# Reordering the instruction streams of a fused cross-attention and mixture-of-experts kernel

**Profiler page.** One profiled execution on the slowest core, in us unless ns is written; L12 is line 12 of the kernel. 1 busy time (PEld: TensorE's weight loads), 2 busy tenths in 40 slices (PEclk: granted clock), 3 DMA queues, 4 the chain that ended last, 5 costly groups with the idle time before them and its releaser, 6 DMA issues. The chain is left out here.

```text
span 406.3 us, 6935 instructions
## 1 busy us (share of the span) xinstructions
PE 307.5 (76%) x1677; PEld 243.5 (60%) x1678; DVE 226.2 (56%) x740; ACT 159.2 (39%) x367; POOL 169.8 (42%) x233
## 2 busy tenths in 40 slices
PE   1569799798798798798798899323999898989500
PEld 0336477576576576576576677312898787878400
DVE  4454545774664664664655724461677676767313
ACT  1415436354354344344345442110445454545200
POOL 3851404437337437328328251561143333334313
PEclk9857779799599689689689956855899999999855
DMA  6800400304003103103003000001111121111054
GB/s 170 245 5 0 120 0 12 110 0 118 29 2 106 39 0 111 34 0 106 8 1 106 9 28 0 14 26 42 29 49 54 46 64 41 55 45 46 15 164 147
DMA packets 24026, 22.32 MB, mean 55 GB/s; under 512 B 7354, under 2 KB 20532, under 8 KB 24000
## 3 DMA queue, kind: packets, MB, share of 16 engines
q1 hardware_dynamic: 21344, 16.72, 14.5%
q0 software_dynamic: 2656, 5.30, 4.3%
HBM read 15.66 MB, written 6.80 MB: 55 GB/s over the span
## 5 line engine op out<-in xcount | busy, mean ns | idle before, releaser
L568 POOL DMA_INDIRECT results<-kvq x39 | 38.3, 983 | 74.1 <-DVE kvq L911 74.1
L969 ACT ACTIVATE prob<-sm,negmax 128x768 f32<-128x768 f32 x32 | 30.0, 936 | 99.8 <-DVE negmax L653 99.8
L1169 PEld LDWEIGHTS O_ps<-kvq,pT 128*128 128x128 f32 x384 | 55.0, 226 | 13.2 <-issue 12.8
L1169 PE MATMUL O_ps<-kvq,pT 128*128 128x64 f32 x384 | 59.8, 316 | 0.4 <-ACT pT L978 0.4
L653 DVE CUSTOM_DVE_ANT_0 sm<-S_ps,mbias,nrq 128x768 f32<-128x768 f32 x32 | 32.5, 1015 | 30.5 <-PE S_ps L1147 21.5
L1146 PE MATMUL S_ps<-kT,qT 64*128 64x512 f32 x64 | 44.0, 773 | 0.9 <-DVE kT L623 0.9
L1155 PE MATMUL Ta<-eye,prob 128*128 128x128 f32 x96 | 21.6, 348 | 24.7 <-ACT prob L969 24.7
L478 POOL DMA_INDIRECT sorted_rows<-rows_out,pos x32 | 32.2, 1007 | 14.4 <-issue 7.2
L1074 ACT ACTIVATE pT<-S_ps 128x342 f32<-128x342 f32 x39 | 17.8, 457 | 51.7 <-PE Ta L1280 36.5
L1299 PE MATMUL O_ps<-w_parts,hT_hi 115*128 x117 | 33.4, 354 | 4.0 <-DVE kvq L911 2.8
L1155 PEld LDWEIGHTS Ta<-eye,prob 128*128 128x128 f32 x96 | 15.3, 180 | 30.2 <-ACT prob L969 26.9
(11 more groups left out here) (183 smaller groups left out, 729.3 us busy)
## 6 DMA issues: line engine op xcount, KB each, us to landing
w_in<-in_w SPq DMA_DIRECT2D x8, 342.0 KB
w_last<-in_w_last SPq DMA_DIRECT2D x8, 342.0 KB
kvq<-sorted_rows SPq DMA_DIRECT2D x39, 65.0 KB, 1.8
cs<-in_ctx SPq DMA_DIRECT2D x8, 192.0 KB, 4.5
w_in<-in_w SPq DMA_DIRECT2D x8, 172.5 KB
kvq<-results SPq DMA_DIRECT2D x2, 640.0 KB, 5.0
sorted_rows<-pad_row POOLq DMA_DIRECT2D x8, 130.0 KB, 5.0
xs<-in_x SPq DMA_DIRECT2D x8, 128.0 KB, 3.6
```

The lines of the kernel that those rows point to most:

```text
L568: nc.gpsimd.indirect_dma_start(out=results[:, :], out_offset=bass.IndirectOffsetOnAxis(ap=xt[q].bitcast(U32)[:, D + 1:ROW], axis=0), in_=y ...
L969: nc.scalar.activation(prob[q][:], sm[q][:], ACT.Exp, bias=negmax[:, q:q + 1], scale=-1.0, accum_out=den[:, u:u + 1]).then_inc(prob_ready, 1)
L1169: ins = nc.tensor.matmul(O_ps[:, u * DH:(u + 1) * DH], pT[q][:, j * P:(j + 1) * P], kvq[par(b)][:, j, D + h * DH:D + (h + 1) * DH], start= ...
```

**Old kernel.**

| | before |
|---|---|
| time, median of 3 runs (lowest, highest) | 411.44 us (410.81, 412.7) |
| the profiled execution, its own time | 408.14 us |
| its span in the profile | 406.3 us |
| busy: TensorE matmuls | 307.5 us (76%) |
| busy: TensorE weight loads | 243.5 us (60%) |
| busy: VectorE | 226.2 us (56%) |
| busy: GpSimd | 169.8 us (42%) |
| busy: ScalarE | 159.2 us (39%) |
| granted TensorE clock, mean | 0.825 |

**Task.**

```python
xn = layernorm(ctx, ...); ln = layernorm(_layernorm(x), ...)
q = ln @ Wq.T
kv = concatenate([xn @ Wkv.T, ln @ Wlkv.T], axis=1)
qn = rmsnorm(q, qn_g) * SCALE            # rmsnorm per head
kn = rmsnorm(k, kn_g)
attn = softmax(where(mask, qn @ kn^T, -max))
x = x + (attn @ v) @ Wo.T + bo
xs = _layernorm(x)
dist = sqrt(max(|xs|^2 + |centroid|^2 - 2 xs @ centroid.T, 1e-12))
w, sel = top_k(dist, 2); w = softmax(w)
for e in range(8):
    h = silu(xs @ Wg[e] + bg[e]) * (xs @ W1[e] + b1[e])
    out = out + we[:, e:e + 1] * (h @ W2[e] + b2[e])
return x + out
```

**Modification.** Only the order of calls differs; no instruction is added or taken out. In VectorE's body, the third maximum of a batch (unit 2) goes to right behind the split, the fourth ahead of the second scaling of the keys, and the next batch's first ahead of the top two. The normalised rows and context of the batch two ahead (xz, cn) move back to behind step 7 of the preparation, and centring to the end of the body. GpSimd takes both powers for the key norms, then the power for the residual's layer norm, and then those of the batch two ahead. TensorE puts the last unit's transposes ahead of a transpose of the routing, the next batch's first scores and two preparation steps ahead of the matmuls of the routing. ScalarE and VectorE each swap a pair of calls ahead of the first body.

```diff
--- before.py
+++ after.py
@@ -501,14 +501,13 @@
             n, m, f = after(b, 1), after(b, -1), after(b, 2)
             if not last:
                 pool_rms(p, n, 0)
+                pool_rms(p, n, 1)
+            if not first:
+                pool_rstd3(p, m)
             if ahead:
                 pool_rstd1(p, f)
-            if not last:
-                pool_rms(p, n, 1)
-            if ahead:
                 pool_xb(p, f)
             if not first:
-                pool_rstd3(p, m)
                 pool_router(p, m)
                 pool_weights(p, m)
             if last:
@@ -768,37 +767,36 @@
             if not last:
                 dve_ss(v, n, 0)
             dve_split(v, b)
+            dve_max(v, b, 2)
             if not last:
                 dve_keys(v, n, 0)
-            if ahead:
-                dve_xz(v, f)
-            if not last:
                 dve_ss(v, n, 1)
-            dve_max(v, b, 2)
-            if ahead:
-                dve_cn(v, f)
             dve_den(v, b, 0)
             dve_o(v, b, 0)
             if not first:
                 dve_x2(v, m)
+            dve_max(v, b, 3)
             if not last:
                 dve_keys(v, n, 1)
-            dve_max(v, b, 3)
             if not first:
                 dve_xf(v, m)
             if not last:
                 dve_prep(v, n, 7)
-                dve_centre(v, n)
+            if ahead:
+                dve_xz(v, f)
+                dve_cn(v, f)
+            if not last:
+                dve_max(v, n, 0)
             if not first:
                 dve_top(v, m)
-            if not last:
-                dve_max(v, n, 0)
             dve_den(v, b, 1)
             dve_o(v, b, 1)
+            if ahead:
+                dve_prep(v, f, 1)
             if not first:
                 dve_place(v, m)
-            if ahead:
-                dve_prep(v, f, 1)
+            if not last:
+                dve_centre(v, n)
 
         @block.vector
         def _(v):
@@ -827,8 +825,8 @@
             dve_xz(v, 1)
             dve_cn(v, 1)
             dve_max(v, 0, 0)
+            dve_prep(v, 1, 1)
             dve_centre(v, 0)
-            dve_prep(v, 1, 1)
             dve_body(v, 0, first=True)
             with v.Fori(0, 2) as i:
                 dve_body(v, (i, 1, 2))
@@ -1053,8 +1051,8 @@
             act_mask(s, 1)
             s.wait_ge(gqk_done, 1)
             act_prep(s, 0, 6)
+            act_prep(s, 1, 0)
             act_exp(s, 0, 0)
-            act_prep(s, 1, 0)
             act_prep(s, 1, 2)
             act_body(s, 0, first=True)
             with s.Fori(0, 2) as i:
@@ -1221,19 +1219,22 @@
             pe_pv(t_, b, 2)
             if not last:
                 pe_prep(t_, n, 7)
+            pe_pT(t_, b, 3)
             if not first:
                 pe_post(t_, m, 2)
-            pe_pT(t_, b, 3)
+            if not last:
+                pe_scores(t_, n, 0)
             if not first:
                 pe_post(t_, m, 3)
-            if not last:
-                pe_scores(t_, n, 0)
             pe_pv(t_, b, 3)
+            if ahead:
+                pe_prep(t_, f, 0)
+                pe_prep(t_, f, 1)
             if not first:
                 pe_post(t_, m, 4)
             if ahead:
-                for step in range(4):
-                    pe_prep(t_, f, step)
+                pe_prep(t_, f, 2)
+                pe_prep(t_, f, 3)
 
         @block.tensor
         def _(t_):
```

**Forecast.** The attention stage was taken as paced by a loop through the engines, none full. Per middle batch 4.1 + 1.5 - 0.3 = 5.3 us, 27 us over five, plus 5 us: 411.4 - 32 = 379 us, range 367 to 393 us.

**Effect.** Change in run time: -11.6%.

| | before | after |
|---|---|---|
| time, median of 4 runs each (lowest, highest) | 411.12 us (408.05, 412.7) | 362.62 us (362.05, 364.63) |
| ratio, 95% interval | | 0.8837 (0.8775 to 0.8899) |
| the profiled execution, its own time | 408.14 us | 362.69 us |
| its span | 406.3 us | 360.5 us |
| granted clock, mean | 0.825 | 0.881 |

The kernel is 48.5 us faster.

What follows compares the result with a forecast made beforehand.

Steps and rivals of the forecast that it cites:

- The wait: Attention stage, each batch's third maximum: starts 4.3 us late behind GpSimd waits, nearly all on the path; gain 4.1 us per batch.
- The half clock: TensorE behind its 4.07 us idle time: most of the slow clock goes too, an estimated 1.5 us per batch.
- The second maximum: Next batch's second maximum on VectorE now stands behind top, o copy, placing, centring and stats: 0.3 us per batch taken off.
- The other orders: GpSimd's key powers first bring second key norms earlier, so kT and next scores should not become the new wait: nothing counted.
- Where the sum applied: Five full middle batches gain 27 us, first and seventh 5 us together, the last batch and the expert stage nothing.
- The other side: Norms two batches ahead wait for GpSimd's last power, top holds TensorE: 6 us lost per batch, 416 us; slower 0.04.

**Why the prediction was wrong.**

The main cause of the measured 48.5 us is that VectorE no longer holds up the maxima of a batch, the third above all, behind waits for GpSimd, so that TensorE neither idles 4.07 us for it nor runs at half clock for 10.2 us behind the idle time. In a middle batch the period fell by 8.3 us, from 30.6 to 22.3 us. With the order of before and TensorE's idle time merely filled with 34 transposes that nothing reads, the kernel took 386.03 us, and a batch 26.3 us at full clock: 4.3 us are the clock, 4.0 us are the wait and the rest of the order. The third maximum's move is not enough by itself: alone it brought 21.5 us (389.75 us), and with all of the change but this move the kernel took 380.98 us.

- *The wait.* The prediction said that the third maximum starts 4.3 us late and that nearly all of it lies on the path, 4.1 us. Right: from the second to the third maximum it went from 9.6 to 5.3 us, and TensorE's 4.07 us of idle time ahead of the transposes went with it.
- *The half clock, the step that failed.* It was sized at 1.5 us per batch, with no working; the only rows beside it were one pair of scores matmuls, 0.95 us slower behind the idle time. It measured 4.3 us: the stretches from the third to the fourth maximum and from there to the next batch fell from 6.6 and 7.6 us to 4.7 and 5.3 us by the filling alone. In the kernel before the clock stood at 0.5 from about 164.9 to 175.1 us, 10.2 us for one idle time, and TensorE was busy for 9.99 us of it. What the estimate left out is the stretch up to where the clock came back. The mean clock in the batch's own row, 0.84 over 30.3 us, holds it: at two levels of 0.5 and 1 that is 2 x 0.16 x 30.3 = 9.7 us at half clock. The Trainium skill (TensorE: Matmul & The Clock Gate, HAM oscillation) describes a loop whose recurring wait makes TensorE start each round at the low level; this trace agrees, with one such fall to 0.5 in each middle batch of before.
- *The second maximum.* The prediction took off 0.3 us since this maximum stands behind more of VectorE's work. It measured 0.5 us (6.7 to 7.2 us).
- *The other orders, taken as nothing.* With the third maximum left late and the idle time filled they are nearly that, the stretches behind it being 4.7 and 5.3 us there and 4.7 and 5.1 us after. Once it is moved they are not. With the third maximum moved alone (389.75 us) the clock still fell, in one batch for 13.5 us behind two idle times of 0.57 and 0.94 us. And with two such idle times filled as well (384.76 us), VectorE's wait of 2.24 us for GpSimd's rstd held the fourth maximum, so that a batch took 25.9 us at full clock against 22.3 us. With all of the change but TensorE's order the kernel took 373.85 us, with the maximum and TensorE's order alone 400.50 us. So TensorE's order made the kernel 10.8 us slower (400.50 against 389.75) under VectorE's old order and 11.2 us faster (373.85 against 362.62) under the new one. The spread makes the sizes rough, 16.4 and 8.1 us by the lowest times, but in neither pair do the ranges meet. In the profiled executions 7 of the 9.7 us by which the first pair differs lie in the last batch and behind it, and not in the batches ahead of it.
- *Where the sum applied.* The forecast had 27 us from the second to sixth batches and 5 us from the first and the seventh together. Measured were 39.1 and 9.0 us; the first batch alone brought 7.8 us, as it too had an idle time ahead of its third unit's transposes (2.47 us) and half clock with it, for 10.2 us. None was expected of the expert stage, and it brought none.
- *The other side.* The way to a slower kernel was xz (the normalised rows of the batch two ahead) waiting for a power of GpSimd and the top two holding TensorE. In the kernel after xz waits in no batch, and TensorE waited 0.15 us for the top two in a middle batch. With TensorE's old order that wait did appear, 1.26 us, so it was a real danger; in the kernel after two preparation steps stand ahead of the matmuls that wait for the top two.

The range, 367 to 393 us, missed because its fast side stopped at 44 us of gain, and full clock through the middle batches put the gain above that.

What stays open: the moves on VectorE other than the third maximum were not run apart from GpSimd's order and from the swapped calls ahead of the first body, so their 16 us (373.85 against 389.75 us, with TensorE's old order in both) aren't divided. The time from the first maximum of the last batch to the experts ranged from 43.4 to 52.9 us over the profiled executions of the eight kernels, with a clock between 0.75 and 0.51, so a few us between two kernels can come from there. That filling the two short gaps restores the clock fully is argued, not shown: that run took 384.76 us and opened other waits.

**What to carry to other kernels.**

Price an idle time of TensorE with the stretch at half clock that follows it, read from where the clock falls to where it comes back; here 4.07 us of idle time cost another 4.3 us. Filling the idle time with work that nothing reads tells the two apart without touching the order. When a call is moved out from behind a wait, look for what the wait will hold next: here it was the fourth maximum. And judge an order on one engine only together with the others': the next batch's first scores moved ahead on TensorE, without their maximum moved ahead on VectorE, made the kernel slower.

**What the runs showed of the hardware.**

Idle times well under 4 us were followed by half clock, but their length does not tell which. The clock fell about 2 us after an idle time of 1.98 us with the third maximum put back, and not behind those of 1.73, 1.50 and 1.48 us in the same run. It fell at or up to about 2 us behind idle times of 1.25 to 1.40 us in five batches with TensorE's old order, and not behind another of 1.40 us. It fell behind 0.57 and 0.94 us with the maximum moved alone, and not behind 0.19 and 1.04 us. And with the maximum and TensorE's order it fell behind two of 2.35 and 2.34 us, and not behind a third of 2.35 us. The Trainium skill (TensorE: Matmul & The Clock Gate, A second HAM failure mode) tells of short idle times between groups of matmuls that make the clock swing between two levels; these runs agree, with 1.40 us as the longest idle time ahead of such a fall with TensorE's old order.

The stretches at 0.5 differed as well: about 3.5 us from 101.0 us on with TensorE's old order, 10.2 us in a middle batch of before, 13.5 us with the maximum alone, 17 us with the maximum put back. By the profile TensorE was busy through all of the last two and for 9.99 us of the 10.2, so up to 17 us of matmuls ran before the clock came back.

Kernels with such falls can repeat less well: the kernel after stayed within 2.6 us over four runs and the one with the maximum put back within 11.4 us, its mean clock between 0.847 and 0.889. It is no rule: the one with the maximum and TensorE's order stayed within 1.8 us.
